# Row sums of two attention units on DVE instead of ACT, and the last quarters of a weight split earlier on POOL

**Profile.** The page is one execution under the profiler, slowest core; times in us unless marked ns, Lnnn a source line. Parts: engine busy times, 40 slices in busy tenths (PEclk is TensorE's granted clock), DMA queues, the critical chain, the costliest instruction groups (busy, mean ns, idle before and its releaser), DMA issues. The chain is left out here.

```text
span 159.9 us, 3389 instructions; the slowest of 8 cores (158.7 to 159.9 us)
## 1 busy us (share of the span) xinstructions
PE 148.5 (93%) x1156; PEld 137.2 (86%) x1156; DVE 119.6 (75%) x327; ACT 100.9 (63%) x244; POOL 102.8 (64%) x79
## 2 busy tenths in 40 slices
PE   7989999999999899999999999999987987999960
PEld 7769987788989899999999999999975676899960
DVE  0062899958458788987777777787898798899984
ACT  3038569999836666766666669958735137447810
POOL 2026678956889688888888888899918683202000
PEclk9999999999999999999999999999999995999999
DMA  4899999600663485887879659800000000000001
GB/s 123 170 315 309 311 321 330 212 0 2 201 194 89 164 283 187 282 249 237 296 188 325 212 157 249 303 16 0 0 2 6 0 0 0 0 4 0 0 2 66
DMA packets 6897, 23.21 MB, mean 145 GB/s; under 512 B 864, under 2 KB 1632, under 8 KB 6752
## 3 DMA queue, kind: packets, MB, share of 16 engines
q1 hardware_dynamic: 6592, 22.74, 45.9%
q10 hardware_dynamic: 288, 0.26, 0.5%
HBM read 22.73 MB, written 0.26 MB: 144 GB/s over the span
## 5 line engine op out<-in xcount | busy, mean ns | idle before, releaser
L350 POOL TENSOR_TENSOR moe_lo<-moe_raw,moe_hi 128x768 fp32r<-128x768 f32 x32 | 59.0, 1847 | 11.2 <-ACT moe_hi L415 10.2
L1098 PE MATMUL sc<-xbT_hi,moe_hi 128*128 128x256 f32 x126 | 35.4, 281 | 0.7 <-POOL moe_lo L350 0.7
L415 ACT ACTIVATE moe_hi<-moe_raw 128x768 fp32r<-128x768 f32 x32 | 27.6, 869 | 12.1 <-PE ring L1098 6.1
L1098 PE MATMUL sc<-xbT_lo,moe_hi 128*128 128x256 f32 x126 | 35.0, 278 | 0.0
L1098 PE MATMUL sc<-xbT_hi,moe_lo 128*128 128x256 f32 x126 | 34.9, 277 | 0.0
L1098 PEld LDWEIGHTS sc<-xbT_hi,moe_hi 128*128 128x128 f32 x126 | 23.7, 188 | 0.9 <-POOL moe_lo L350 0.9
L342 POOL TENSOR_TENSOR rstd<-ve,neghalf 128x1 f32<-128x1 f32 (+1 forms) x14 | 8.1, 583 | 25.1 <-DVE ve L635 25.1
L1098 PEld LDWEIGHTS sc<-xbT_lo,moe_hi 128*128 128x128 f32 x126 | 23.8, 189 | 0.0
L1098 PEld LDWEIGHTS sc<-xbT_hi,moe_lo 128*128 128x128 f32 x126 | 23.7, 188 | 0.0
L849 DVE TENSOR_TENSOR hx_lo<-sc,hx_hi 128x256 fp32r<-128x256 f32 x32 | 13.6, 424 | 10.9 <-ACT hx_hi L530 10.3
L530 ACT ACTIVATE hx_hi<-sc 128x256 fp32r<-128x256 f32 x32 | 12.0, 374 | 6.6 <-DVE sc L844 6.6
(11 more groups left out here) (243 smaller groups left out, 432.3 us busy)
## 6 DMA issues: line engine op xcount, KB each, us to landing
moe_raw<-in_moe SPq DMA_DIRECT2D x16, 768.0 KB, 5.9
w_raw<-in_w SPq DMA_DIRECT2D x8, 512.0 KB, 7.9
wq<-in_wq SPq DMA_DIRECT2D x4, 256.0 KB, 8.2
wv<-in_wv SPq DMA_DIRECT2D x2, 512.0 KB, 10.0
wo<-in_wo SPq DMA_DIRECT2D x1, 1024.0 KB, 13.1
wk<-in_wk SPq DMA_DIRECT2D x3, 256.0 KB, 7.5
small<-in_rows SPq DMA_DIRECT2D x1, 384.0 KB, 14.3
ctxT<-in_ctxT ACTq DMA_DIRECT2D x2, 128.0 KB, 4.3
```

The costliest lines, as they stand in the source:

```text
L350: pool.tensor_tensor(moe[1][:, s, :], moe_raw[:, e // 2 % RAW_SLOTS, e % 2, :], moe[0][:, s, :].bitcast(F32), ALU.subtract).then_inc(wlo_d ...
L415: act.activation(moe[0][:, e % SPLIT_SLOTS, :], moe_raw[:, e // 2 % RAW_SLOTS, e % 2, :], ACT.Copy).then_inc(whi_done, 1)
L1098: ins = pe.matmul(out, stationary(p, k), moving(q, k), start=k == 0 and n == 0, stop=k == chunks - 1 and n == 2)
```

**Starting point.**

| | us |
|---|---|
| time, median of 3 runs | 161.96 (161.95 to 161.99) |
| span of the profiled execution, slowest core (core 0) | 159.9 |
| spans of the other cores | 158.7 to 159.8 |
| PE busy | 148.5 (93%) |
| DVE busy | 119.6 (75%) |
| ACT busy | 100.9 (63%) |
| POOL busy | 102.8 (64%) |
| ACT, exponentials and accumulator reads of the third unit | 29.72 to 32.45 |
| ACT, the same of the fourth unit | 32.93 to 35.67 |
| longest waits of PE after 28 us: for ACT's `z` (L581) | 1.4 |
| for POOL's `moe_lo` (L350) | 0.7 |
| for ACT's `cp` (L551) | 0.7 |
| for DVE's `vs` (L714), the values of the fourth unit | 0.3 |
| granted TensorE clock from 132 to 136 us, cores 0 to 7 | 0.59, 1.00, 1.00, 1.00, 0.63, 1.00, 1.00, 1.00 |

**Reference program.**

```python
x = x + tanh(g_xattn[0]) * attention16(layernorm(x), ctx)      # 16 heads of 64, softmax over 128 keys
x = x + tanh(g_ffn[0]) * moe32(layernorm(x))                   # 32 experts, 8 chosen
x = x + tanh(g_xattn[1]) * attention1(layernorm(x), ctx)       # one head of 256
x = x + tanh(g_ffn[1]) * moe4(layernorm(x))                    # 4 experts of 512, 2 chosen

scores = einsum('bqhd,bkhd->bhqk', q, k) / sqrt(64)
attn = softmax(scores, axis=2)                                 # over the queries axis
out = einsum('bhqk,bkhd->bqhd', attn, v).reshape(b, n, 1024) @ W_O
hid = relu(layer_norm(einsum('bsd,edh->bseh', h, w1)))         # moe4
expert_out = einsum('bseh,ehd->bsed', hid, w2)
```

**Modification.** For the third and fourth unit (`u` 2 and 3) ACT computes the exponentials without its accumulator, and DVE sums the exponentials of the unit, 128x1024 values in SBUF, into the same eight columns before it takes the reciprocal. The low part of `xbT` for the second tile moves on DVE ahead of the values `cv` of the second attention. On POOL the four quarters of `w2` for expert 3 move: two right behind expert 0, two behind the power of norm C0; they were behind C1 (with experts 1 and 2), H00, H01 and H11. PE's waits for the split follow the new order.

```diff
--- before.py
+++ after.py
@@ -44,7 +44,8 @@
 XA_AT = CH - 4
 DENSE_FROM = 22
 SECOND_FROM = 27
-THIRD_AFTER = ("H00", "H01", "H11")
+SUMMED_BY_DVE = (2, 3)
+SECOND_LO = (0, 3, 3, 3, 3, 1, 2)
 W1_AFTER = (6, 8, 10, 12)
 E1, H1 = 4, 512
 HC1 = H1 // P
@@ -223,8 +224,8 @@
             "ctx_high ctx_split xa_turned xa_hi wv_high wv_split wo_high wo_split c_high c_split")
         o_hi = sems("o_hi0 o_hi1 o_hi2 o_hi3")
         wq_high, wq_split = (sems(" ".join(f"{n}{c}" for c, _ in WQ_PARTS)) for n in ("wq_high", "wq_split"))
-        kq_out, xa_out, s_done, neg_done, exp_done, rinv_done, vs_done, pv_done, o_out, o_done, xa_upd = sems(
-            "kq_out xa_out s_done neg_done exp_done rinv_done vs_done pv_done o_out o_done xa_upd")
+        kq_out, xa_out, s_done, neg_done, exp_done, sums_done, rinv_done, vs_done, pv_done, o_out, o_done, xa_upd = sems(
+            "kq_out xa_out s_done neg_done exp_done sums_done rinv_done vs_done pv_done o_out o_done xa_upd")
 
         xb_turned, xb_hi, xb_lo, gate_hi, gate_lo, blog_done, bsilu_done, b_step, share_done = sems(
             "xb_turned xb_hi xb_lo gate_hi gate_lo blog_done bsilu_done b_step share_done")
@@ -392,15 +393,18 @@
 
             pool.wait_ge(down_done, TILES * (EXPERTS - SPLIT_SLOTS + 3))
             second_lo(0)
+            pool.wait_ge(down_done, TILES * (EXPERTS - 3))
+            for quarter in range(2):
+                second_lo(3, quarter)
             for name, _ in NORMS[NORM_NO["C0"]:NORM_NO["O0"]]:
                 rsqrt(name)
+                if name == "C0":
+                    for quarter in range(2, 4):
+                        second_lo(3, quarter)
                 if name == "C1":
                     pool.wait_ge(xc_centred, TILES)
                     second_lo(1)
                     second_lo(2)
-                    second_lo(3, 0)
-                if name in THIRD_AFTER:
-                    second_lo(3, THIRD_AFTER.index(name) + 1)
 
         @block.scalar
         def _(act):
@@ -420,8 +424,11 @@
                 act.wait_ge(neg_done, u + 1)
                 for j in halves:
                     for c in range(UC):
-                        ins = act.activation(probs[:, b, 2 * (c0 + c) + j, :], sc[2 * (u % 2) + j][:, at_tile(c)], ACT.Exp,
-                                             bias=neg[:, u, c, j:j + 1], accum_out=sums[:, u, c, j:j + 1])
+                        out, scored, bias = probs[:, b, 2 * (c0 + c) + j, :], sc[2 * (u % 2) + j][:, at_tile(c)], neg[:, u, c, j:j + 1]
+                        if u in SUMMED_BY_DVE:
+                            ins = act.activation(out, scored, ACT.Exp, bias=bias)
+                        else:
+                            ins = act.activation(out, scored, ACT.Exp, bias=bias, accum_out=sums[:, u, c, j:j + 1])
                 if 1 in halves:
                     ins.then_inc(exp_done, 1)
 
@@ -707,6 +714,10 @@
 
                 b, c0 = unit(u)
                 dve.wait_ge(exp_done, u + 1)
+                if u in SUMMED_BY_DVE:
+                    dve.tensor_reduce(sums[:, u, :, :].rearrange("p c j -> p (c j)"), probs[:, b, 2 * c0:2 * c0 + UH, :], AX_X, ALU.add
+                                      ).then_inc(sums_done, 1)
+                    dve.wait_ge(sums_done, SUMMED_BY_DVE.index(u) + 1)
                 dve.reciprocal(rinv[:, u, :, :], sums[:, u, :, :]).then_inc(rinv_done, 1)
                 dve.wait_ge(rinv_done, u + 1)
                 dve.wait_ge(job_done, done_value(f"V{u}"))
@@ -767,6 +778,7 @@
             x_b_lo(0)
             add_attention(1)
             x_b(1)
+            x_b_lo(1)
             dve.wait_ge(cv_done, 1)
             dve.wait_ge(bv_done, 1)
             dve.scalar_tensor_tensor(cv[:, :, 0:D], sc[1][:, :].rearrange("p (t n) -> p t n", t=TILES), tg[:, 1:2],
@@ -774,7 +786,6 @@
             dve.wait_ge(cv_out, 1)
             for t in range(TILES):
                 dve.bn_stats(vstats[:, t, :], cv[:, t, 0:D]).then_inc(vst_done, 1)
-            x_b_lo(1)
 
             def values_mean():
                 for t in range(TILES):
@@ -1398,7 +1409,7 @@
                     if c % 2 == 0:
                         pe.wait_ge(ax_lo, n + 1)
                     if c == 0:
-                        pe.wait_ge(w2_lo, e + 1)
+                        pe.wait_ge(w2_lo, max(n + 1 for n, expert in enumerate(SECOND_LO) if expert == e))
                     for t in range(TILES):
                         for k, (p, q) in enumerate(PASSES):
 
@@ -1412,7 +1423,7 @@
 
                 e = E1 - 1
                 pe.wait_ge(oacc_done, TILES * (e - 1))
-                pe.wait_ge(w2_lo, E1 + 3)
+                pe.wait_ge(w2_lo, len(SECOND_LO))
                 for t in range(TILES):
                     for c in range(HC1):
                         n = 2 * e + c // 2
```

**Estimate beforehand.** PE is busy for 93% of the span, so only work in front of its few waits counts. Fourth unit +0.5, wait for `z` -0.53, clock there -0.4: about -0.4 us, giving 161.6 us, range 160.8 to 162.5.

**Effect.** New time over old: 1.0165, so slower.

| | before | changed |
|---|---|---|
| time, median of 4 runs each on one chip, us | 161.95 (161.93 to 161.99) | 164.81 (163.74 to 165.17) |
| ratio, 95% interval | | 1.0165 (1.0116 to 1.0215) |
| span of the profiled execution, slowest core | 159.9 | 162.8 |
| spans of all cores in it | 158.7 to 159.9 | 159.9 to 162.8 |
| centring of `aq` on DVE, two instructions together | 0.61 | 2.17 |

The changed kernel is slower by 1.65% (the ratio above), and its cores and runs differ from each other far more than those of the kernel before.

A forecast was written before the change was run, and what follows sets the result against it.

The forecast's parts named there:

- The moves on POOL: At 131 us, without POOL's quarter beside a norm's shift, PE's 1.41 us wait for `z` falls by 0.53 us.
- ACT ends earlier, which frees DVE's idle time; the chain then runs through DVE alone: Fourth attention unit: ACT loses sixteen accumulator reads, DVE's idle time absorbs part of the reductions; PE 0.5 us later.
- DVE's two idle times of 0.95 and 0.74 us: DVE waiting behind ACT before the low part of the second unit's output (0.95) and before the fourth reciprocal (0.74).
- the forecast's own rows: Profile rows at 131 us: a norm's shift on DVE takes 0.67 us instead of 0.14, held by POOL's quarter.
- The reductions: Attention: two more DVE reductions of 1024 elements, about 1.1 us each, 2.2 us with the step to the reciprocal.
- the forecast's own sum: Fourth unit: 2.2 us of reductions less 0.95 and 0.74 us of DVE idle time, PE 0.5 us later.
- PE's longer wait lowers its clock: Part of the strongest way to the other side, with costlier reductions and small gain at 131 us: 162.5 us; slower 0.26.
- The forecast's 0.9 us: At 131 us: 0.53 us off PE's wait for `z`, and some 0.4 us from sparing the slowest cores' clock near 0.6.

**Why the prediction was wrong.**

**The main cause.** The forecast was 161.6 us, the measured time 164.81. Moving the row sums of the third and fourth attention unit from ACT's accumulator to DVE let ACT end earlier. POOL, which waits for ACT, then began the low part of the second expert's weights at 34.7 us instead of 36.7 (core 3), and it fell on the two DVE instructions that centre `aq`: 2.17 us instead of 0.61, right in front of the last row sum that PE was waiting for. PE stood still for 2.8 us instead of 0.3, and behind that the granted clock of TensorE fell on four of eight cores. The spans that follow are those of the slowest of the four cores of a die, as a mean over dies. With POOL's instruction alone held back until `aq` was centred, the span was 159.2 us instead of 162.5, against 159.8 for the kernel before, and one execution took 161.24 us, against 161.54 to 161.96. With POOL's early start left and the centring moved behind the last row sum instead, the span was 158.4 us, against 160.0 for the kernel before on that chip. So the net loss hangs on this collision: of the 4.4 us that the moved sums cost, from 158.1 to 162.5, it and the lowered clock behind it make 3.4.

**The sum by parts**, in the same spans. With the sums back on ACT and all else as changed: 158.1 us. Two reductions without the collision, POOL's instruction being held back: 159.2 us, so 1.1 us for them and for POOL's later start, which no run separates. The collision with the clock spared, by dummy matmuls that filled PE's wait: 160.9 us, so 1.7 us for the collision itself; the trace shows 1.56 us of it as the longer centring. The changed kernel: 162.5 us, so 1.6 us for the clock. The moves on POOL and of the low part of `xbT` give back 1.7 us, from 159.8 to 158.1. In all 1.1 + 1.7 + 1.6 - 1.7 = 2.7 us, against 2.86 in the measured time. The parts are differences between neighbouring runs and add up by construction; the runs are from three sets, in which the kernel before differs by 0.2 us.

**"ACT ends earlier, which frees DVE's idle time; the chain then runs through DVE alone": this step failed.** The first half held: ACT needed 2.0 us for eight exponentials instead of 2.73, and DVE's two idle times of 0.95 and 0.74 us went away. But the forecast followed ACT's earlier end only to DVE. The same end also releases POOL, and a DVE instruction can be held until POOL's is over. That was in the forecast's own rows, where a shift took 0.67 instead of 0.14 us beside a POOL instruction; it was applied at 131 us and not at 35, where the centring took 2.17 us instead of 0.61 and the values came 2.5 us later instead of 0.5.

**The reductions: right in kind, a little small in size.** 1.1 us each was forecast, 1.21 was measured, 1.25 with the step to the reciprocal; with that the forecast's own sum, less the two idle times of 0.95 and 0.74 us, gives 0.8 us instead of 0.5. With the collision taken away, the fourth unit's product started 0.9 us later behind the third than in the kernel before (2.3 us apart instead of 1.4).

**The clock: the forecast named the danger and priced it too low.** "PE's longer wait lowers its clock" was its strongest way to the other side, with 162.5 us. In the runs a wait of 2.8 us lowered the clock on four of eight cores, and, where only the sums had moved, on five of the six cores that came to it at full clock; a wait of 1.2 us there lowered it on none of six, while the wait of 1.41 us for `z` in the kernel before was followed by 0.59 and 0.63 on two of eight. A core that is hit needs 10.7 to 11.9 us instead of 9.2 for the stretch behind. By the mean clocks of the four runs, which cores are hit changes from run to run, and the slowest core is among the lowest in each; that fits the spread from 163.74 to 165.17 us. The Trainium skill, "TensorE: Matmul & The Clock Gate", section "What's actually happening", says that the clock is gated by how busy the engine has been, with half rate as the idle state. The trace agrees: 0.50 on one core behind the wait, and 1.00 on six of six cores once dummy matmuls filled it.

**The moves on POOL: right, and larger than forecast.** PE's wait for `z` fell by 0.83 us, from 1.41 to 0.58, not by 0.53: the first quarter had also held a shift on the path, which the forecast took to be hidden behind PE's matmuls. These are its rows in the kernel before, core 0; in the changed kernel that shift takes 0.16 us:

```profile
128.28 0.74 POOL L391 TENSOR_TENSOR w_lo<-w_raw,w_hi 128x256 fp32r<-128x256 f32 x1
128.35 0.68 DVE L924 SCALAR_TENSOR_TENSOR shift<-mv,rstd 128x1 f32<-128x1 f32 x1
```

From PE's first transposition for the second attention to the end, a core whose clock does not fall needs 41.2 us instead of 42.4, and the fall near 0.6 that two cores of the kernel before had at 132 us did not come. From the fourth unit's product to that transposition it needs 79.9 us with the moves and without, so no gain shows there from the earlier low part of `xbT`. The forecast's 0.9 us became 1.7. Without the sums the change would have been worth about 1%: 160.14 us in one execution, against 161.54 to 161.96.

**What the traces say of the hold.** DVE's centring has one tensor input in SBUF and was held until POOL's instruction ended; the reduction from SBUF took 1.21 us beside POOL's work and 1.21 alone. The Trainium skill, "SBUF — State Buffer", section "Who interferes with whom", puts it this way: `tensor_scalar` in its two-port mode takes a port pair that DVE shares with GpSimd (POOL), and whoever comes first keeps it for its whole instruction; a DVE instruction with two SBUF inputs contends with a GpSimd instruction that reads SBUF; and `tensor_reduce` never contends on this chip. The durations agree with all three: 2.17 against 0.61 us for the centring, 0.67 against 0.14 for the shift with its two SBUF inputs, 1.21 in both cases for the reduction. That the centring runs in the two-port mode no trace shows, and no run here shows POOL held by DVE.

**What to carry to other kernels.**

Taking work off an engine moves the start of everything that it releases: follow each of its consumers, also those off the critical path, and lay their new windows beside the other engines' work. On DVE and POOL look at each pair that newly overlaps, and keep a DVE instruction that POOL can hold out of the chain that PE waits for; with the centring put behind that chain, or POOL's instruction put behind the centring, the kernel came out below the kernel before here (158.4 against 160.0 us and 159.2 against 159.8). A wait of TensorE is priced with the clock behind it: here 1.6 us on the slowest core on top of a wait that had grown by 2.5 us.

**What was not expected of the hardware.**

The same wait of 2.8 us lowered the granted clock on some cores and not on others of one execution (0.50 on core 3, 1.00 on core 4), and the mean clocks of the other runs show other cores hit. A dummy matmul call of 128 float32 columns counts as two matmuls and takes 0.24 us of PE at full clock. An exponential of 128 columns with an accumulator read takes 0.34 us of ACT, without it 0.25.
